# Slot numbers at the end of a block instead of early in the next one (attention and mixture-of-experts layer, one core)

## The chip, the core and the metric
The kernel runs on one core of a Trainium2 chip. The metric is the time of one launch on the device in microseconds (us). The kernel before took 877.64 us (median of 3 runs, 870.29 to 880.09).

## The reference
The input `x` is 16 sequences of 512 tokens with 128 features. Two stages follow one another, each with a residual and a layer norm:

- Attention without softmax: `q = silu(x Wq)`, `k = silu(x Wk)`, `v = x Wv`, 16 heads of 8, a rotary-like product with cosines and sines, `energy = (q k^T) * lower triangle`, `out = energy v`, then `out Wo`, times `sigmoid(x G1 G2)`, a layer norm with gamma and beta, and `x1 = layernorm(x + that)`.
- A feed-forward part on `x1`: a shared expert `silu(x1 sg) * (x1 su) sd`, and 8 routed experts of which each token takes the best 2. For each expert the reference keeps the first 1280 tokens, in the order of tokens, that chose it:

```python
logits = xn @ router_w.T
topk_p, topk_i = jax.lax.top_k(softmax(logits), 2)
order = argsort(~sel, stable=True); dispatch = order[:, :capacity]   # capacity = 1280
xg = xf[dispatch]; eout = (silu(xg @ rg) * (xg @ ru)) @ rd
routed = zeros.at[dispatch].add(eout * w)
```

So a routed token needs a place, a *slot*, in the list of its expert: the number of tokens before it that chose the same expert. Its row is written there (the *dispatch*), and the experts read those lists later.

## The kernel before
The work of the first stage runs in blocks, one for each of the 16 sequences, with two more at the end. In block b, TensorE computes the projections of sequence b+1, the attention of b, the output projection of b-1, and for blocks 2 to 11 the shared expert of sequence b-2 (eight pairs of gate and up, then the down projection early in the next block). All engines follow orders written out by hand in `step(b, par)`; the order of calls is the order in which instructions are issued, and every wait is a counted semaphore (`need`). A wait at the head of an engine's queue holds up all that is behind it.

The blocks come in kinds: `first_blocks` (0 and 1), `with_feed_forward` (2 to 11), `with_spare_pairs` (12 to 14) and `last_block` (15). `DIRECT` is 10 and `B` is 16. `shared_turn(b - 1)` is not None for b from 3 to 12.

The steps that matter here, on VectorE (DVE):

- `read_positions(b)` (L1161, L1162), near the end of a block, reads from PSUM how many tokens chose each expert before each token, and `mean_square(b)` just ahead of it ends with L1127, for which GpSimd (POOL) waits.
- `slots(b, par)` (L1164 to L1179) turns that into `slot`: `seen_f`, `slotv`, `seen`, a copy into `x1`, two products `pick`, a sum `slotf`, and the clipped `slot`. It is nine small instructions.
- `mask_state` (L1038), `mask` (L1029) read energies and states of attention from PSUM. `shared_hidden` (L1057) multiplies gate and up; `hidden_lo` (L1065) makes the low part of the product, with both inputs in SBUF.
- `scale_x1(b - 1, par)` (L1082, L1084) writes the normed rows `x1` of the sequence, four instructions and one for the token numbers. It waits for `rr` of POOL.
- `input_lo` (L1190) and `rows_of_block_lo` (L1195) make the low parts of inputs for TensorE.

In blocks 3 to 11, VectorE begins with `mask_state(b, 0)`, `hidden_lo` 3 and 4, `scale_x1`, `hidden_lo` 5 to 7, `input_lo`, `mask(b, par, 0)` and `mask_state(b, 1)`.

TensorE (PE) begins a block with `states_and_out(0)`, the first three eighths of the down projection, `input_turned` (L1715) and `turn_x1` (L1896), which transposes the `x1` that `scale_x1` has written. Then come `energies(0)` and the rest of the down projection. Block 12 has `turn_x1` later, behind `project(f, 0)`.

POOL does in every block, in this order: `rs` (L521), `rr` (L527), `xb` (L532, an add over 128x512 in SBUF), and then the dispatch (L558): eight indirect DMAs of 128 rows, which wait for `slot`, the token numbers and the routing weights of the block. SyncE issues the loads of x, the copies of Q into the layout by head, and the stores of sums.

Of the kernel before, what the change touches and what calls it, by code (L numbers as in the profile page):

```python
# [55 lines left out]
def build(nc, x, wqk, wvg, g1t, g2, wo, gamma, beta, theta, rwt, rg, ru, rd, sg, su, sd, out):  # L56
# [3 lines left out]
    with ctx:  # L60
# [187 lines left out]
        def need(eng, s, value):  # L248

            if value > 0:  # L250
                eng.wait_ge(s, value)
# [14 lines left out]
        def shared_turn(b):  # L266


            if 2 <= b < DIRECT + 2:
                return b - 2  # L270
            return None
# [684 lines left out]
        def _(dve):  # L956
# [76 lines left out]
            def mask_state(b, k):  # L1033

                if within(b, 0, B - 1) and k < NS:
                    need(dve, pe_S, NS * b + k + 1)
                    need(dve, pe_av, 4 * (b - 1) + (k + 1) // 2 + 1)
                    v.tensor_tensor(SM[:, k], SBK[:, 0:128], headmask[:].rearrange("p t n -> p (t n)"),  # L1038
                                    ALU.mult).then_inc(v_S, 1)
# [10 lines left out]
            def shared_hidden(b, f, q=None):  # L1050

                q = shared_turn(b) if q is None else q
                if q is not None:
                    n = 8 * q + f
                    need(dve, a_sf, n + 1)
                    need(dve, pe_up, n + 1)
                    v.tensor_tensor(sf[:, n % SF], sf[:, n % SF], UB[:], ALU.mult).then_inc(v_h, 1)  # L1057

            def hidden_lo(b, f, q=None):

                q = shared_turn(b) if q is None else q
                if q is not None:
                    n = 8 * q + f
                    need(dve, a_hh, n + 1)
                    v.tensor_tensor(hs_lo[f], sf[:, n % SF], hs_hi[:, f].bitcast(f32), ALU.subtract).then_inc(v_hl, 1)  # L1065
# [10 lines left out]
            def scale_x1(b, buf):  # L1076

                need(dve, g_r2, b)
                need(dve, g_sc, P * (b - 1))
                need(dve, sp_x1b, rows_stored(b - 1))  # L1080
                for c in range(NC):
                    v.tensor_scalar(x1[:, buf, c, 0:D], s1[:, c], mv2[:, c, 0:1], rr[:, buf, 0, c:c + 1],  # L1082
                                    ALU.subtract, ALU.mult).then_inc(v_x1, 1)
                v.tensor_scalar(x1[:, buf, :, D], x1[:, buf, :, D], 2.0 * S, None, ALU.add).then_inc(v_tok, 1)  # L1084
# [44 lines left out]
            def copy_logits(b):  # L1129

                need(dve, pe_lg, b - 1)
                v.tensor_copy(lg[:].rearrange("p c e -> p (c e)"), PB[1][:, 0:8 * NC]).then_inc(v_lg, 1)
# [31 lines left out]
            def slots(b, par):  # L1164

                v.tensor_reduce(seen_f[:], mb[:].rearrange("p c e -> p e c"), AX.X, ALU.add).then_inc(v_P, 1)
                need(dve, v_P, 4 * (b - 2) + 2)
                need(dve, v_pos, b + 1)
                v.tensor_tensor(slotv[:], slotv[:], over[:], ALU.add).then_inc(v_P, 1)
                v.tensor_tensor(seen[:], seen[:], seen_f[:], ALU.add).then_inc(v_M, 1)  # L1170
                need(dve, v_P, 4 * (b - 2) + 3)
                v.tensor_copy(x1[:, par, :, D + 1], ixf[:, 0]).then_inc(v_e0, 1)
                for k in (0, 1):
                    v.tensor_tensor(pick[:, NC * k:NC * (k + 1)], oh[:, NC * k:NC * (k + 1)], slotv[:],
                                    ALU.mult).then_inc(v_M, 1)
                need(dve, v_M, 6 * (b - 2) + 6)
                v.tensor_reduce(slotf[:], pick[:], AX.X, ALU.add).then_inc(v_P, 1)
                need(dve, v_P, 4 * (b - 2) + 4)
                v.tensor_scalar(slot[:, par], slotf[:], float(SLOTS), None, ALU.min).then_inc(v_slot, 1)  # L1179

            def step(b, par):
# [55 lines left out]
                def with_feed_forward():  # L1237

                    mask_state(b, 0)
                    if shared_turn(b - 1) is not None:  # L1240
                        hidden_lo(b - 1, 3)
                        hidden_lo(b - 1, 4)
                        scale_x1(b - 1, par)
                        for f7 in (5, 6, 7):
                            hidden_lo(b - 1, f7)
                    input_lo()
                    mask(b, par, 0)
                    mask_state(b, 1)
                    if shared_turn(b - 1) is not None:
                        slots(b - 1, 1 - par)  # L1250
                    rows_of_block_lo()
                    mask_state(b, 2)
                    if shared_turn(b - 1) is not None:
                        shared_add(b - 3, x1[:, 1 - par, :, 0:D])
                    shared_hidden(b, 0)
                    mask(b, par, 1)
                    mask_state(b, 3)
                    hidden_lo(b, 0)
                    shared_hidden(b, 1)
                    turn(f, fp, 0)  # L1260
                    gate_norm(b)
                    gate_moments(b)
                    mask_state(b, 4)
                    hidden_lo(b, 1)
                    copy_logits(b)
                    shared_hidden(b, 2)
                    mask(b, par, 2)
                    mask_state(b, 5)
                    hidden_lo(b, 2)
                    turn(f, fp, 1)  # L1270
                    shared_hidden(b, 3)
                    turn(f, fp, 2)
                    turn(f, fp, 3)
                    shared_hidden(b, 4)
                    two_best(b)
                    choices(b, par)
                    centre(b)
                    add_input(b)
                    mask_state(b, 6)
                    shared_hidden(b, 5)  # L1280
                    mask(b, par, 3)
                    second_moments(b)
                    shared_hidden(b, 6)
                    mean_square(b)
                    read_positions(b)
                    shared_hidden(b, 7)

                def with_spare_pairs():

                    s0, s1 = spare_turn(b, 0), spare_turn(b, 1)  # L1290
                    mask_state(b, 0)
                    if b == DIRECT + 2:
                        hidden_lo(b - 1, 3)
                        hidden_lo(b - 1, 4)
                        scale_x1(b - 1, par)
                        for f7 in (5, 6, 7):
                            hidden_lo(b - 1, f7)
                    else:
                        scale_x1(b - 1, par)
                    input_lo()  # L1300
                    if b > DIRECT + 2:
                        hidden_lo(b - 1, spare_turn(b - 1, 1), SPARE)
                        shared_hidden(b, s0, SPARE)
                    mask(b, par, 0)
                    mask_state(b, 1)
                    if b == DIRECT + 2:
                        slots(b - 1, 1 - par)
                        rows_of_block_lo()
                    mask_state(b, 2)
                    if b == DIRECT + 2:  # L1310
                        shared_add(b - 3, x1[:, 1 - par, :, 0:D])
                    else:
                        hidden_lo(b, s0, SPARE)
                    turn(f, fp, 0)
                    mask(b, par, 1)
                    mask_state(b, 3)
                    gate_norm(b)
                    turn(f, fp, 1)
                    copy_logits(b)
                    gate_moments(b)  # L1320
                    mask_state(b, 4)
                    if b == DIRECT + 2:
                        shared_hidden(b, s0, SPARE)
                    mask(b, par, 2)
                    mask_state(b, 5)
                    turn(f, fp, 2)
                    turn(f, fp, 3)
                    if b == DIRECT + 2:
                        hidden_lo(b, s0, SPARE)
                    two_best(b)  # L1330
                    choices(b, par)
                    mask_state(b, 6)
                    centre(b)
                    add_input(b)
                    shared_hidden(b, s1, SPARE)
                    mask(b, par, 3)
                    second_moments(b)
                    mean_square(b)
                    read_positions(b)
                    slots(b, par)  # L1340
# [789 lines left out]
```

## Time and profile before

| | before |
|---|---|
| median of 3 runs | 877.64 us |
| lowest, highest | 870.29, 880.09 us |
| the profiled execution: its time | 880.93 us |
| its span | 879.2 us |
| mean granted clock of TensorE in it | 0.965 |
| busy: PE, PEld, DVE, ACT, POOL | 821.2, 669.1, 612.1, 355.4, 390.8 us |

The span is from the first to the last instruction of the profiled execution. "Busy" is the time in which an engine had an instruction under way; PE is the matmuls of TensorE and PEld its weight loads, which overlap. Times in timelines are us from the start of the span.

### The profile page before, as it was taken

How to read it: one execution, taken by the hardware profiler on the slowest of the kernel's cores; microseconds unless marked ns; L12 is line 12 of the kernel's file. 1: busy time of each engine (PE TensorE's matmuls, PEld its weight loads, DVE VectorE, ACT ScalarE, POOL GpSimd, SP SyncE). 2: the span in 40 equal slices, each digit the busy share in tenths (PEclk: the TensorE clock that was granted, in tenths of full speed). 3: DMA queues.
4: the chain of work that ended last, by engine and by line, in shares of the span. 5: the costliest groups of instructions: out<-in, count | busy, mean ns of one | idle time of the engine just before them, and what ended most of it. 6: DMA issues, size and time to landing. Idle time of an engine off the chain costs nothing.

```text
span 879.2 us, 27733 instructions
## 1 busy us (share of the span) xinstructions
PE 821.2 (93%) x11178; PEld 669.1 (76%) x11178; DVE 612.1 (70%) x1945; ACT 355.4 (40%) x744; POOL 390.8 (44%) x363
## 2 busy tenths in 40 slices
PE   5887999999999999999998988979999999999995
PEld 3565777777777777777776766668999999998875
DVE  6465978879797897979788858784544444443675
ACT  6322534445354453544433422122333333232576
POOL 3502141342414224241434354276288777776433
PEclk9986999999999999999999968899999999999998
DMA  4513111111111111111122211031255554433454
GB/s 133 165 39 143 39 40 37 51 53 35 51 38 44 50 37 57 32 49 37 45 69 50 52 44 43 4 97 54 100 97 97 96 94 93 63 49 34 116 152 143
DMA packets 74478, 59.88 MB, mean 68 GB/s; under 512 B 10163, under 2 KB 64234, under 8 KB 74352
## 3 DMA queue, kind: packets, MB, share of 16 engines
q1 hardware_dynamic: 57584, 42.10, 17.2%
q0 software_dynamic: 16768, 16.01, 10.0%
q8 instruction: 89, 1.46, 0.7%
q14 instruction: 37, 0.30, 0.1%
HBM read 23.99 MB, written 28.89 MB: 60 GB/s over the span
## 4 chain that ended last, share of the span: by engine, by line
PE 75%; DVE 11%; issue 7%; POOL 3%; ACT 2%; DMA 1%; DVEq 0%; POOLq 0%; ACTq 0%; SPq 0%
PE bank L1563 6%; PE bank L1565 5%; PE bank L1564 5%; PE energy_and_gate_banks L1563 5%; PE energy_banks L1622 5%; PE bank L2050 4%; PE bank L1665 4%; PE energy_and_gate_banks L1645 4%; PE energy_and_gate_banks L2050 4%; PE energy_and_gate_banks L1565 3%; PE energy_and_gate_banks L1564 3%; PE energy_banks L1563 3%; PE energy_banks L1565 3%; PE energy_banks L1564 3%; PE bank L1907 2%
## 5 line engine op out<-in xcount | busy, mean ns | idle before, releaser
L558 POOL DMA_INDIRECT dispatched_rows<-x,slot x128 | 131.2, 1025 | 114.7 <-DVE slot L1179 75.0
L586 POOL DMA_INDIRECT summed_rows<-VP,goal_i x80 | 123.7, 1546 | 42.2 <-issue 22.7
L527 POOL TENSOR_TENSOR rr<-vq,minus_half 128x8 f32<-128x8 f32 x16 | 26.2, 1640 | 211.3 <-DVE vq L1127 211.3
L903 ACT ACTIVATE sq<-energy_banks 128x512 f32<-128x512 f32 (+1 forms) x96 | 50.6, 527 | 120.1 <-PE energy_banks L1565 119.8
L1057 DVE TENSOR_TENSOR sf<-sf,bank 128x512 f32<-128x512 f32 x88 | 60.4, 686 | 43.3 <-PE bank L1565 40.9
L1029 DVE TENSOR_TENSOR EM<-energy_and_gate_banks,causal 128x512 f32<-128x512 f32 x64 | 44.0, 687 | 35.7 <-PE energy_banks L1645 34.0
L658 ACT ACTIVATE hidden_rounded<-sf 128x512 fp32r<-128x512 f32 x88 | 55.5, 630 | 32.9 <-DVE sf L1057 32.9
L648 ACT ACTIVATE sf<-energy_and_gate_banks 128x512 f32<-128x512 f32 x88 | 52.7, 599 | 37.8 <-PE energy_and_gate_banks L1565 35.0
L621 ACT ACTIVATE sq<-bank 128x512 f32<-128x512 f32 x64 | 38.3, 599 | 60.9 <-PE bank L1565 54.7
L1563 PE MATMUL bank<-xgT_hi,we_hi 128*128 128x512 f32 (+1 forms) x112 | 48.3, 431 | 11.9 <-DVE xgT_lo L1190 9.8
L1622 PE MATMUL energy_banks<-EM,VP 64*32 64x64 f32 x4096 | 59.1, 232 | 0.0
L1665 PEld LDWEIGHTS bank<-VP,Kt 64*64 64x64 f32 x896 | 36.8, 140 | 29.3 <-issue 18.0
L1665 PE MATMUL bank<-VP,Kt 64*64 64x64 f32 x896 | 52.6, 239 | 5.9 <-DVE SM L1038 5.7
L626 ACT ACTIVATE oT<-energy_banks 128x128 f32<-128x128 f32 x64 | 17.8, 278 | 93.4 <-PE energy_banks L1622 92.2
L1645 PEld LDWEIGHTS energy_and_gate_banks<-QM,KT 32*64 32x64 f32 x1024 | 30.9, 137 | 28.1 <-issue 27.8
L1563 PE MATMUL energy_and_gate_banks<-xgT_hi,ws_hi 128*128 128x512 f32 x108 | 50.1, 464 | 2.1 <-DVE xgT_lo L1524 1.3
L1622 PEld LDWEIGHTS energy_banks<-EM,VP 64*32 64x32 f32 x4096 | 47.6, 109 | 5.2
L1645 PE MATMUL energy_and_gate_banks<-QM,KT 32*64 32x128 f32 x1024 | 46.4, 291 | 4.6 <-issue 2.0
L1467 DVE TENSOR_TENSOR he<-sq,bank 128x512 f32<-128x512 f32 (+1 forms) x48 | 28.8, 599 | 26.8 <-PE bank L1565 21.9
L1563 PE MATMUL bank<-xgT_hi,ws_hi 128*128 128x512 f32 x108 | 44.3, 410 | 2.4 <-DVE he L1392 1.9
L1645 PE MATMUL energy_banks<-QM,KT 32*64 32x128 f32 x1024 | 46.3, 292 | 0.0
L1564 PE MATMUL bank<-xgT_lo,we_hi 128*128 128x512 f32 (+1 forms) x112 | 44.2, 395 | 0.0
(238 smaller groups left out, 2271.4 us busy)
## 6 DMA issues: line engine op xcount, KB each, us to landing
QM<-QT SPq DMA_DIRECT2D x256, 32.0 KB, 2.0
dispatched_rows<-empty POOLq DMA_DIRECT2D x8, 655.0 KB
QM<-dispatched_rows SPq DMA_DIRECT2D x8, 655.0 KB, 6.0
xin<-in_x SPq DMA_DIRECT2D x16, 256.0 KB, 2.8
QM<-summed_rows SPq DMA_DIRECT2D x16, 256.0 KB, 2.8
out_x<-QM SPq DMA_DIRECT2D x16, 256.0 KB, 3.2
summed_rows<-empty SPq DMA_DIRECT2D x13, 256.0 KB, 2.1
dispatched_rows<-x,slot POOLq DMA_INDIRECT x128
```

Source lines behind the costliest of these rows:

```text
L558: g.indirect_dma_start(out=xg_d, out_offset=bass.IndirectOffsetOnAxis(ap=slot[:, par, j:j + 1], axis=0), in_=x1[:, par, j % NC, :], in_off ...
L586: g.indirect_dma_start(out=sum_d, out_offset=bass.IndirectOffsetOnAxis(ap=goal_i[:, par, t:t + 1], axis=0), in_=ye[:, par, t, :], in_offse ...
L648: a.activation(sf[:, n % SF], GB[:], ACT.Silu).then_inc(a_sf, 1)
L658: a.activation(hs_hi[:, f], sf[:, n % SF], ACT.Copy).then_inc(a_hh, 1)
L1057: v.tensor_tensor(sf[:, n % SF], sf[:, n % SF], UB[:], ALU.mult).then_inc(v_h, 1)
L1563: t.matmul(dst, w_hi, x_hi, start=True, stop=False)
L1564: t.matmul(dst, w_hi, x_lo, start=False, stop=False)
L1565: return t.matmul(dst, w_lo, x_hi, start=False, stop=True)
L1622: ins = t.matmul(AV2[32 * j:32 * j + 32, s, cols], VP[keys, par, c, 32 * h:32 * h + 32], EM[keys, c % 2, h % 8 // 4, h % 4 // 2 * 4 + h // ...
L1645: ins = t.matmul((EG2, EB2)[r // 2][T * s:T * (s + 1), r % 2, 2 * T * t2:2 * T * (t2 + 1)], KT[rows, par, t2, P * c + T * s:P * c + T * (s ...
L1665: ins = t.matmul(SBK[64 * j:64 * j + 64, T * half:T * half + T], Kt[tok, par, c, P * half + 64 * j:P * half + 64 * j + 64], v_rows(par, c, ...
L2050: ins = t.matmul((OB, SBK)[hp][:, P * c:P * (c + 1)], he[:, hp, f, P * c:P * (c + 1)], wd[:, par, f], start=(f == 0), stop=(f == 3))
```

## The change
VectorE calls `slots(b, par)` as the last step of blocks 2 to 11, instead of `slots(b - 1, 1 - par)` behind `mask_state(b, 1)` in blocks 3 to 12. Ten calls move; nothing is added or removed.

```diff
@@ with_feed_forward() of VectorE @@
                     mask(b, par, 0)
                     mask_state(b, 1)
-                    if shared_turn(b - 1) is not None:
-                        slots(b - 1, 1 - par)
                     rows_of_block_lo()
                     mask_state(b, 2)
@@
                     mean_square(b)
                     read_positions(b)
                     shared_hidden(b, 7)
+                    slots(b, par)
 
                 def with_spare_pairs():
@@
                     if b == DIRECT + 2:
-                        slots(b - 1, 1 - par)
                         rows_of_block_lo()
```

## Rows read from the trace of the kernel before

**Rows 1.** The page, the chain that ended last, by engine.
```profile
PE 75%; DVE 11%; issue 7%; POOL 3%; ACT 2%; DMA 1%; DVEq 0%; POOLq 0%; ACTq 0%; SPq 0%
```

**Rows 2.** The chain of waits: start us, us, what; start of block 7.
```profile
257.50 1.77 DVE xgT_hi L1065
259.27 1.04 DVE x L1082 x4
260.36 0.65 PE bank L1896 x4
```

**Rows 3.** Waits in 100 to 420 us: us in total, times, longest.
```profile
POOL dispatched_rows L558 <- DVE slot L1179: 67.5, 9, 7.6
...
PEld bank L1896 <- DVE x L1082: 3.1, 9, 0.4
```

**Rows 4.** Busy by stretch: PE, PEld, DVE, ACT, POOL, PEclk, DMA share, GB/s.
```profile
257.00:294.70 37.70, 37.33 (x623) 28.94 (x605) 32.03 (x102) 17.66 (x38) 12.36 (x12) 1.00 0.17 44
```

**Rows 5.** Timeline of VectorE, start of block 7: start us, us, instruction.
```profile
256.69 0.28 DVE L1038 TENSOR_TENSOR SM<-bank,headmask 128x128 f32<-128x128 f32 x1
256.89 0.68 DVE L1065 TENSOR_TENSOR we_lo<-sf,hidden_rounded 128x512 fp32r<-128x512 f32 x1
257.49 1.78 DVE L1065 TENSOR_TENSOR xgT_hi<-sf,hidden_rounded 128x512 fp32r<-128x512 f32 x1
259.19 1.11 DVE L1082 TENSOR_SCALAR x<-s,mv,rr 128x128 f32<-128x128 f32 x4
...
264.09 0.20 DVE L1166 TENSOR_REDUCE seen_f<-mb 128x8 f32<-128x32 bf16 x1
...
264.62 0.29 DVE L1174 TENSOR_TENSOR pick<-oh,slotv 128x32 f32<-128x32 f32 x2
...
265.28 0.69 DVE L1195 TENSOR_TENSOR xgT_lo<-x1T,xgT_hi 128x512 fp32r<-128x512 f32 x1
```

**Rows 6.** Timeline of PE, the same stretch.
```profile
259.65 0.60 PE L1715 MATMUL bank<-ident,xin 128*128 128x128 f32 x4
260.36 0.65 PE L1896 MATMUL bank<-ident,x 128*128 128x128 f32 x4
...
268.50 0.50 PE L1563 MATMUL energy_and_gate_banks<-xgT_hi,ws_hi 128*128 128x512 f32 x1
```

**Rows 7.** Timeline of POOL, blocks 7 and 13.
```profile
257.13 1.59 POOL L532 TENSOR_TENSOR xb<-xin,bet 128x512 f32<-128x512 f32 x1
266.21 1.03 POOL L558 DMA_INDIRECT dispatched_rows<-x,slot  x1 [7.49 <-DVE slot L1179]
...
277.24 1.04 POOL L521 TENSOR_TENSOR rs<-ve,minus_half 128x4 f32<-128x4 f32 x1 [0.69 <-DVE ve L1097]
...
479.79 1.27 POOL L532 TENSOR_TENSOR xb<-xin,bet 128x512 f32<-128x512 f32 x1
```

**Rows 8.** Timeline of VectorE, `scale_x1` of two later blocks.
```profile
479.87 2.06 DVE L1082 TENSOR_SCALAR x<-s,mv,rr 128x128 f32<-128x128 f32 x4 [0.16 <-POOL rr L527]
...
585.86 1.29 DVE L1082 TENSOR_SCALAR x<-s,mv,rr 128x128 f32<-128x128 f32 x4 [0.61 <-POOL rr L527]
```

**Rows 9.** Timelines of VectorE (two rows) and PE (two), block 12.
```profile
448.47 1.11 DVE L1082 TENSOR_SCALAR x<-s,mv,rr 128x128 f32<-128x128 f32 x4
...
453.17 0.28 DVE L1038 TENSOR_TENSOR SM<-bank,headmask 128x128 f32<-128x128 f32 x1
454.72 0.60 PE L1896 MATMUL bank<-ident,x 128*128 128x128 f32 x4
455.25 0.45 PE L1665 MATMUL bank<-VP,Kt 64*64 64x64 f32 x8
```

**Rows 10.** Busy by stretch, as in rows 4, in blocks 12 to 15.
```profile
476.80:480.30 3.50, 3.50 (x70) 2.47 (x57) 3.07 (x21) 0.88 (x2) 2.11 (x2) 0.51 0.16 33
470.00:476.80 6.80, 4.96 (x92) 3.65 (x100) 6.63 (x34) 3.17 (x7) 0.00 (x0) 1.00 0.13 25
...
446.70:560.00 113.30, 100.29 (x1976) 77.53 (x1966) 86.28 (x312) 33.17 (x80) 47.74 (x43) 0.85 0.19 48
```

## The prediction
> **What bounds the kernel now.** I read the chain first, then the waits, then one block engine by engine. The chain that ended last is 75% TensorE and 11% VectorE [rows 1]. In blocks 3 to 11 it leaves TensorE at one place: where a block begins, it runs along VectorE, over the second `hidden_lo` and the four instructions of `scale_x1`, and comes back to TensorE at `turn_x1`, L1896 [rows 2]. The waits say the same: nine times, once a block, the weight load of L1896 waits for `x`, 3.1 us in all, 0.34 each [rows 3]. It is a short wait, but one that is already open, so VectorE has no slack there: L1715 ends at 260.25, `x` is written at 260.30, L1896 starts at 260.36 [rows 5, 6]. Apart from this TensorE has work at nearly every moment: 37.33 of 37.70 us, at full granted clock [rows 4].
>
> **What moves.** `slots` runs from its first instruction at 264.09 to the start of the next step at 265.28, which is 1.19 us [rows 5]. Where it stands now, this costs nothing: `rows_of_block_lo` behind it ends at 265.97, and the first gate matmul that reads its result starts at 268.50, 2.5 us later [rows 5, 6]. Taking it away there frees VectorE and speeds up no one, so I put the gain at nothing.
>
> Its new place is behind `shared_hidden(b, 7)`, where now `mask_state(b, 0)` starts at 256.69, and everything from there to `scale_x1` is back to back on VectorE: 256.69, 256.89, 257.49, 259.19 [rows 5]. All of it is queued behind `slots`, and TensorE waits for the last of it.
>
> **What it costs in blocks 3 to 11.** Two terms.
>
> 1. The instructions themselves: +1.19 us ahead of `scale_x1`.
>
> 2. A stall that changes its victim. The `hidden_lo` at 257.49 takes 1.78 us, the one before it 0.68 [rows 5]. That is 1.10 us in which it stands still, and in that time POOL's `xb` runs, from 257.13 for 1.59 us, where it takes 1.27 in block 13 [rows 7]. In block 13 the same `xb` meets `scale_x1`, whose four instructions take 2.06 us in place of 1.11, 0.95 more [rows 5, 8]. So an instruction of VectorE that meets `xb` waits until about 0.13 to 0.24 us before its recorded end. After the change `xb` still starts at 257.13, for `rr` before it hangs on L1127, which doesn't move. But VectorE is now in `slots`: the `pick` products, 0.53 us into it (264.62 less 264.09) [rows 5], come at 257.22. They read two tiles of SBUF, as `hidden_lo` does, and I take them for the new victim: `xb` would end at 257.13 + 1.27 = 258.40, and `pick` go on at 258.16 to 258.27, 0.94 to 1.05 late. I take 1.00. The two `hidden_lo` behind it then find POOL idle and take their 0.60 us from start to start.
>
> `scale_x1` then starts at 256.69 + 1.19 + 1.00 + 0.20 + 0.60 + 0.60 = 260.28 in place of 259.19, 1.09 us later, and TensorE with it. Nine blocks: 9 x 1.09 = 9.8 us.
>
> The trace shows no `pick` beside `xb`, so the stall is bounded from both sides. If such short instructions don't compete, the first `hidden_lo`, at 258.08, is stopped for 0.1 us at most, and a block costs 1.19 - 1.10 + 0.10 = 0.19 us. If `xb` gets in only behind both `pick`, near 257.5, it ends near 258.7 and stops that `hidden_lo` for about 0.5: 0.59 us. Above stand 1.05 for `pick`, and 0.18 more in `scale_x1`, which now has the dispatch beside it: at 585.86 it took 1.29 in place of 1.11 with dispatches under way [rows 8]. That gives 1.32 us. So nine blocks cost 1.7, 5.3 or up to 11.9 us. I stay at 9.8 because `pick` is an instruction of the kind that is stopped in rows 5, and reaches POOL's instruction 0.1 us after its start.
>
> The Trainium skill, "SBUF — State Buffer", section "Who interferes with whom", says that a VectorE instruction with two SBUF inputs and a GpSimd instruction that reads SBUF exclude each other in whole, and that the order of issue decides who waits. The stalled `hidden_lo` and `scale_x1` agree with it. By that rule `pick` is stopped and the sum is 9.8; by the view that only long instructions collide it would be 1.7.
>
> **The tenth call, in block 12.** There `x` is ready at 449.58 and L1896 starts at 454.72; the tightest of the other readers is L1665 at 455.25, for the state masked by 453.45, 1.8 us of slack [rows 9]. A delay of 1.1 to 1.3 us is covered: nothing. If that cover were gone, one block more would cost 1.1.
>
> **The queues that the step is moved past.** The dispatch is POOL's. Its eight indirect DMAs start 0.93 us after `slots` has ended (265.28 to 266.21) [rows 5, 7], so now near 256.69 + 1.19 + 1.00 + 0.93 = 259.8, behind `xb`. They end near 270 and not at 276.5. Behind them is `rs`, which waits 0.69 us for VectorE today [rows 7], so it isn't late now and won't be sooner. What POOL waited for `slot`, 67.5 us over nine blocks [rows 3], is idle time of an engine off the chain; it is worth nothing. SyncE has no instruction that waits for `slot` in these blocks; its loads and copies follow TensorE and VectorE and shift with the block. Semaphore values stay what they were, so no wait is new; only the places change.
>
> Does a later wait give the delay back? It would have to be one on something that doesn't shift. Behind L1896 TensorE waits for results of VectorE and ScalarE that are made from its own, and it has 0.37 us idle in the whole block [rows 4]. So nothing comes back.
>
> **Sum.** Profiled execution: 880.93 + 9.8 = 890.7 us. It lies 3.3 us above the median of the runs shown; against that median it is 877.64 + 9.8 = 887.4 us, 1.1% slower.
>
> **The rivals.**
>
> *A, the stall goes and pays for the step.* `xb` runs beside short instructions and stops none of them; 0.19 to 0.59 us a block, 879.3 to 882.9 us. For it: several of the nine read one tile only, and `xb` may slip in between. Against: both products read two. Chance 0.15.
>
> *B, nothing.* TensorE's delay at L1896 is given back by a wait that rows 4 don't name, or the early dispatch frees something worth as much. 877.6 us. Against it is the 0.37 us idle. Chance 0.08. That the dispatch doesn't start earlier at all, since `xb` stands ahead of it, is ruled out by 258.7 against 266.2 [rows 7]; and it would not change the sum.
>
> *C, faster, by the clock.* From 446.7 to 560.0 us the mean granted clock is 0.85 [rows 10], so some 34 us pass at the lower of its two levels (1.2 in place of 2.4 GHz). The change brings blocks 12 to 15 to another moment, and with a dispatch of block 12 that is over sooner they may keep the full clock. At most half of 34 us, 17, comes back: 877.64 + 9.8 - 17 = 870.4 us. It turns the sign once more than 20 of the 34 us are won. The runs of one and the same kernel lie 9.8 us apart, so something of the sort happens by itself; nothing in the change aims at it. Chance 0.10, of which 0.06 beyond 1%.
>
> *D, dearer, by the clock.* The gap at L1896 grows from 0.34 to 1.4 us. Ahead of the fall at 476.8 TensorE was busy 4.96 of 6.80 us, and then ran 3.5 us at 0.51 [rows 10], about 1.7 us lost. Were that to happen in each of nine blocks, 15 us more: 903 us; in three of them 893. Against it: even with the longer gap TensorE is busy some 37.3 of 38.8 us of a block, and the down projection stands right ahead of the gap. Chance 0.07.
>
> **The numbers.** About 1% (8.8 us) is what a measurement of this kernel can tell from no change. The forecast has 0.60; it lies so close above 1% that I give 0.46 of it to slower and 0.14 to within 1%. A gives 0.14 to within and 0.01 to slower, B 0.08 to within, C 0.06 to faster and 0.04 to within, D 0.07 to slower. Slower 0.54, within 0.40, faster 0.06. The range goes from B's 877.6, rounded down, over A and the forecast's upper bound of 889.5 to D's 893 and a little more, for the spread of medians: 877 to 894. C and the far end of D are left out. Cases of slower and within hold most of the chance; the forecast's own range is 885 to 891.
>
> **What would show it.** In the trace of the changed kernel: the wait of L1896's weight load for `x` near 1.4 us a block, 13 us over nine, in place of 3.1; L1065 on `xgT_hi` back at 0.69 us each; the mean of `pick`, L1174, near 0.7 us in blocks 2 to 11; blocks of 38.9 in place of 37.8 us; POOL's wait for `slot` nearly gone. The second term is wrong if L1174 stays short and a `hidden_lo` is still long. The whole is wrong if L1896 doesn't wait longer, or if the blocks keep their 37.8 us.

## The result and the profile after

The changed kernel takes 889.39 us (median of 10 runs, 886.70 to 891.86), the kernel before 874.80 us in the same job (10 runs, 870.29 to 880.09): the ratio is 1.0167 with a 95% interval of 1.0135 to 1.0199. So the change costs 14.6 us. The profiled execution took 886.8 us with a span of 885.1, against 880.93 and 879.2 before. That pair is only 5.9 us apart, since the one lies at the lower end of its kind and the other above all ten that its median is made from; where the missing 9 us are is said at the end of this section.

Waits of the changed kernel in 100 to 430 us (us in total, times, longest); they answer to [rows 3]. L1894 is `turn_x1`, L1896 before.

```profile
PEld bank L1894 <- DVE x L1082: 14.0, 9, 1.6
POOL dispatched_rows L558 <- DVE slot L1179: 13.8, 9, 1.6
```

The dispatch comes earlier, as was meant: POOL waits 13.8 us for `slot` and no longer 67.5. TensorE pays: its weight load waits 14.0 us for `x` in nine blocks, 3.1 before.

Timeline of VectorE at the start of block 7, the counterpart of [rows 5]:

```profile
262.42 0.20 DVE L1166 TENSOR_REDUCE seen_f<-mb 128x8 f32<-128x32 bf16 x1
...
262.88 1.28 DVE L1172 COPY x<-ixf 128x4 f32<-128x4 f32 x1
264.08 0.28 DVE L1174 TENSOR_TENSOR pick<-oh,slotv 128x32 f32<-128x32 f32 x2
...
264.73 0.29 DVE L1038 TENSOR_TENSOR SM<-bank,headmask 128x128 f32<-128x128 f32 x1
...
265.53 0.69 DVE L1065 TENSOR_TENSOR xgT_hi<-sf,hidden_rounded 128x512 fp32r<-128x512 f32 x1
266.13 1.11 DVE L1082 TENSOR_SCALAR x<-s,mv,rr 128x128 f32<-128x128 f32 x4
```

`slots`, which is eight instructions, takes 2.31 us here (262.42 to 264.73) and not 1.19, since one of them, the copy of four numbers a partition, takes 1.28 us. The second `hidden_lo` is back at 0.69 us, from 1.78. From the first instruction behind `shared_hidden(b, 7)` to `scale_x1` it is 3.71 us (262.42 to 266.13), before 2.50 (256.69 to 259.19): 1.21 us more.

Timelines of PE and POOL in the same stretch, the counterparts of [rows 6, 7]:

```profile
265.38 0.60 PE L1713 MATMUL bank<-ident,xin 128*128 128x128 f32 x4
267.30 0.66 PE L1894 MATMUL bank<-ident,x 128*128 128x128 f32 x4 [1.32 <-DVE x L1082]
```
```profile
262.85 1.28 POOL L532 TENSOR_TENSOR xb<-xin,bet 128x512 f32<-128x512 f32 x1
265.66 1.47 POOL L558 DMA_INDIRECT dispatched_rows<-x,slot  x1 [1.52 <-DVE slot L1179]
...
283.97 1.04 POOL L521 TENSOR_TENSOR rs<-ve,minus_half 128x4 f32<-128x4 f32 x1 [7.56 <-DVE ve L1097]
```

From L1713 to L1894 it is 1.92 us, before 0.71. POOL's `xb` starts 0.03 us ahead of the copy and ends at 264.13, with the copy at 264.16. The dispatch starts 0.28 us behind L1713, where it was 6.56 behind L1715, so 6.3 us sooner in its block, and then POOL has nothing to do for 7.56 us before `rs` (0.69 before): all that was won is idle time.

Busy by stretch, columns as in [rows 4]:

```profile
110.00:113.40 3.40, 3.40 (x10) 2.62 (x9) 2.47 (x5) 0.01 (x1) 2.71 (x3) 0.50 0.12 39
...
227.20:266.10 38.90, 37.37 (x605) 28.82 (x605) 31.95 (x102) 17.64 (x38) 12.48 (x12) 1.00 0.16 44
...
305.00:345.40 40.40, 38.83 (x605) 30.05 (x605) 32.10 (x102) 17.69 (x38) 12.50 (x12) 0.96 0.16 43
462.20:560.00 97.80, 85.37 (x1818) 66.14 (x1802) 78.55 (x289) 32.12 (x76) 44.86 (x42) 0.91 0.22 53
```

From one `scale_x1` to the next it is 38.8 to 39.1 us in place of 37.8 to 38.2. Three of the nine take 40.4 to 41.0 us: in those the granted clock stands at 0.50 for 3.4 us, from 110.0, 151.0 and 308.0 us on, each 1.9 us behind the start of `turn_x1`. The kernel before has no such stretch in blocks 3 to 11. In blocks 12 to 15 it is the other way round in this pair, 0.91 against 0.85 [rows 10], or some 18 us at the lower clock against some 34, and that gives 7.8 us back: from the start of `scale_x1` in block 12 to the end of the span it is 422.9 us after (462.21 to 885.1) and 430.7 before (448.47 to 879.2). The mean granted clock of the kernel before goes from 0.958 to 0.980 over the 63 executions of it that ran beside the experiments, so the spans of two single executions say little of the change. I compare the starts of `scale_x1` in blocks 3 and 12:

| kernel | `scale_x1` of block 3, of block 12 | between | lower clock there |
|---|---|---|---|
| before | 107.49, 448.47 | 340.98 | none |
| changed | 106.90, 462.21 | 355.31 | three times 3.4 us |

Of the 14.3 us between the two, 9.5 are the queue's: nine times 1.05 us, by which an undisturbed block is longer (38.91 on average against 37.86). The other 4.8 us are the clock's, 1.6 in each of the three disturbed blocks. That holds for this pair of executions; how the 14.6 us of the medians divide is taken up behind the experiments.

### The profile page after: what moved, and what is told of

Same layout as the page of the kernel before. It is cut to its first block and busy times, and to the rows that moved or that the text cites. A ratio compares the mean times of both kernels' runs of the same rounds, so it can differ in the third digit from the quotient of the medians.

```text
span 885.1 us, 27733 instructions
## 1 busy us (share of the span) xinstructions
PE 817.4 (92%) x11178; PEld 666.4 (75%) x11178; DVE 613.7 (69%) x1945; ACT 355.6 (40%) x744; POOL 391.9 (44%) x363
## 5 line engine op out<-in xcount | busy, mean ns | idle before, releaser
L558 POOL DMA_INDIRECT dispatched_rows<-x,slot x128 | 135.9, 1062 | 55.0 <-issue 37.9
L521 POOL TENSOR_TENSOR rs<-ve,minus_half 128x4 f32<-128x4 f32 x16 | 16.7, 1042 | 116.9 <-DVE ve L1097 116.9
L1620 PE MATMUL energy_banks<-EM,VP 64*32 64x64 f32 x4096 | 56.8, 229 | 0.0
L1038 DVE TENSOR_TENSOR SM<-bank,headmask 128x128 f32<-128x128 f32 x112 | 32.0, 286 | 30.3 <-PE bank L1663 30.3
```

The source lines that it names most:

```text
L558: g.indirect_dma_start(out=xg_d, out_offset=bass.IndirectOffsetOnAxis(ap=slot[:, par, j:j + 1], axis=0), in_=x1[:, par, j % NC, :], in_off ...
L1620: ins = t.matmul(AV2[32 * j:32 * j + 32, s, cols], VP[keys, par, c, 32 * h:32 * h + 32], EM[keys, c % 2, h % 8 // 4, h % 4 // 2 * 4 + h // ...
```

## The experiments

Theory Q: all of the loss comes from VectorE's queue ahead of `scale_x1`, in two terms (the instructions of `slots`, and what changes in the stall beside `xb`) and a consequence of them, a gap of TensorE behind which the clock falls at times. Theory P: the earlier dispatch itself costs, by what POOL does beside VectorE. Every ratio is to the kernel before in the same job, with its 95% interval.

**1. `slots` early in the next block, behind `scale_x1`.** In the changed kernel:

```diff
-                    slots(b, par)              # end of block b
@@ head of block b, b = 3 to 12
                         scale_x1(b - 1, par)
+                        slots(b - 1, 1 - par)
```

> slots(b-1) stands early in the next block again, but right behind scale_x1 instead of behind mask_state(b, 1); so it comes 5 us earlier than in the kernel before and out of the way of turn_x1. Theory Q (the loss is the queue of VectorE ahead of scale_x1): the wait of L1896's weight load for x is back at 0.3 us a block, the second hidden_lo takes 1.78 us again, and the time is that of the kernel before, 0 to 1 us off, 14 us under the changed kernel. Theory P (the earlier dispatch costs, by POOL's work beside VectorE's): the dispatch starts near 263 rather than 266, so a part of the 14 us stays, 3 us or more.

Measured: 876.86 us, 1.0005 (0.9975 to 1.0035). Its waits in 100 to 430 us, and VectorE's timeline:

```profile
POOL dispatched_rows L558 <- DVE slot L1179: 33.2, 9, 3.8
...
PEld bank L1895 <- DVE x L1082: 3.0, 9, 0.4
```
```profile
255.94 1.78 DVE L1065 TENSOR_TENSOR xgT_hi<-sf,hidden_rounded 128x512 fp32r<-128x512 f32 x1
257.64 1.11 DVE L1082 TENSOR_SCALAR x<-s,mv,rr 128x128 f32<-128x128 f32 x4
...
258.74 0.20 DVE L1166 TENSOR_REDUCE seen_f<-mb 128x8 f32<-128x32 bf16 x1
```

The whole loss is gone though the dispatch starts 4 us sooner in its block than in the kernel before. As Q says. From block 3 to block 12 it is 339.6 us (106.58 to 446.17), 1.4 less than before. A cost of P of 3 us would still be just inside the interval, whose upper end is 3.1 us, so the next run asks P alone.

**2. `slots` at the end, the dispatch held back.** In the changed kernel, on POOL:

```diff
                     need(gp, a_tw, b - 1)
+                    if within(b, 2, 11):
+                        need(gp, v_mask, 8 * (b + 1) + 2)
```

> The changed kernel, but in blocks 2 to 11 POOL starts the dispatch only when VectorE has done mask(b+1, 0), near the time at which it started in the kernel before. slots stays at the end of the block. Theory Q: nothing of the loss goes, 14 to 15 us over the kernel before, the gap at turn_x1 stays at 1.3 us. Theory P: the dispatch is where it was, so the loss shrinks to 10 us or less.

Measured: 889.99 us, 1.0130 (1.0075 to 1.0184). Waits in 100 to 430 us, and the first dispatch of a block on POOL:

```profile
POOL dispatched_rows L560 <- DVE EM L1031: 61.2, 8, 7.7
...
PEld bank L1896 <- DVE x L1084: 13.8, 9, 1.6
```
```profile
269.59 1.03 POOL L560 DMA_INDIRECT dispatched_rows<-x,slot  x1 [7.65 <-DVE EM L1031]
```

The dispatch is late again and the loss is what it was: 13.8 us of waits for `x`, and a median within 1 us of the changed kernel's. The interval, 6.6 to 16.1 us, also holds the 10 us that P expected; the trace decides. From block 3 to block 12 it is 352.4 us (107.82 to 460.26), 11.5 more than before, with blocks of 38.9 us as in the changed kernel and one fall of the clock. P is refuted.

**3. More work of VectorE behind `slots`.** In the changed kernel:

```diff
                     slots(b, par)
+                    for k in range(6):
+                        v.bn_stats(idle_out[:, k], zeros[:])
```

> The changed kernel with six bn_stats of a 128x128 tile more (1.2 us of VectorE, one SBUF input each, result unused) behind slots in blocks 2 to 11. Theory Q with no slack: another 1.2 us a block in front of scale_x1, 9 times, 10.5 to 11 us more by the queue alone, so 25 us over the kernel before, and more than that if the longer gap (2.5 us) brings more falls of TensorE's clock. A rival, that some of a delay is taken up by other waits of the block: less than 8 us more.

Measured: 915.31 us, 1.0439 (1.0380 to 1.0499). Waits and busy time, 100 to 440 and 446 us:

```profile
PEld bank L1897 <- DVE x L1083: 21.7, 8, 2.7
```
```profile
100.00:446.00 346.00, 321.47 (x4947) 247.64 (x4946) 274.43 (x892) 144.84 (x304) 114.48 (x93) 0.95 0.15 40
```

25.9 us more than the changed kernel. The six instructions take 1.17 us a block, 10.5 us in nine. From block 3 to block 12 it is 378.4 us (107.86 to 486.23), 23.1 more than in the changed kernel; the 12.6 beyond the 10.5 I put down to the clock. Its mean is 0.95 over the 346 us shown, so about 35 us passed at the lower level there, and no block is under 41.5 us. With the 4.8 that the changed kernel loses, that makes some 17 us lost by the clock in these nine blocks. The rival, less than 8 us more, is out.

**4. The gap filled.** In the changed kernel, on TensorE:

```diff
                 if 3 <= b <= 11:
+                    for k in range(9):
+                        t.transpose(PB[1][:, 0:P], ident[:], ident[:])
                     need(pe, v_x1, 4 * (b - 1))
```

> The changed kernel, but in blocks 3 to 11 TensorE makes nine transposes of the identity (results overwritten) just ahead of turn_x1, so that the 1.3 us in which it waits for x hold work of 1.2 us. The chain isn't longer: x comes when it came. Theory Q with a share for the clock: the three short stretches at the lower clock behind turn_x1 (near 110, 151 and 308 us in the changed kernel) are gone, about 4.7 us, and what stays over the kernel before is the queue's 9.8 us. If the clock has no part in the loss behind turn_x1: 14 to 15 us as in the changed kernel.

Measured: 888.60 us, 1.0145 (1.0100 to 1.0189). Timeline of PE, and busy time:

```profile
263.64 1.15 PE L1894 MATMUL bank<-ident 128*128 128x128 f32 x9
265.13 0.66 PE L1899 MATMUL bank<-ident,x 128*128 128x128 f32 x4 [0.34 <-DVE x L1082]
```
```profile
108.00:458.00 350.00, 343.91 (x5525) 268.28 (x5523) 288.20 (x910) 159.51 (x333) 113.87 (x100) 1.00 0.16 42
```

From block 3 to block 12 the clock is at full level throughout, and `scale_x1` goes from 108.06 to 458.47: 350.4 us, 9.4 more than before, in place of 14.3. So in the trace the queue's share stands alone, and it is near the sum of 9.8 that the prediction made. The medians can't tell: 12.0 us over the kernel before, with an interval from 8.8 to 16.6 that holds both 9.4 and 14.3. Nor is the clock higher over whole executions: its mean is 0.968 in the six of this kernel and 0.968 in the twelve of the changed one.

**5. The stall taken away: `xb` ahead of `rr`.** In the changed kernel, on POOL:

```diff
+                if within(b, -1, 14):      # xb, was behind rr
+                    ...
                 if within(b, 1, B):
                     need(gp, v_ve, 2 * b)
                     g.tensor_tensor(rr[:, 1 - par], ...)
-                if within(b, -1, 14):
-                    ...
```

> The changed kernel with one step of POOL moved: xb is made ahead of rr in every block, as soon as add_input is done, where VectorE has instructions with one SBUF input only. If the stall is the second half of the loss: the copy L1172 in slots, 1.28 us now, takes 0.17; scale_x1 starts 1.1 us earlier against shared_hidden(b, 7), L1894 waits 0.3 to 0.5 us and no longer 1.3; the short stretches at the lower clock in blocks 3 to 11 are gone. 875 to 879 us, 10 to 14 under the changed kernel. If the copy waits for something other than xb (rr, or the write itself): it stays at 1.28 us and the time at 889.

Measured: 871.56 us, 0.9921 (0.9896 to 0.9947), 3.4 us below what was expected. The rows of one line show its count and shortest, median and longest duration in ns; first the changed kernel, then this one and its wait in 100 to 430 us:

```profile
L1172 DVE COPY x<-ixf x16: 157/1282/1296, 103.6 to 601.6; 128x4 f32<-128x4 f32 x16
```
```profile
L1172 DVE COPY x<-ixf x16: 170/172/173, 102.9 to 587.1; 128x4 f32<-128x4 f32 x16
...
PEld bank L1894 <- DVE x L1082: 4.1, 9, 0.5
```

The copy waited for `xb` and nothing else. With the stall gone, 1.1 us a block, it is 340.5 us from block 3 to block 12 (105.05 to 445.52), with no lower clock there: the time of the kernel before, in which `slots` stood elsewhere and the stall was there. The end of the block isn't quite free as a place for `slots` even so, as experiment 8 shows: with the same edit and the old place it is 338.2 us.

**6. Which instruction is stopped: the copy last.**

```diff
-                v.tensor_copy(x1[:, par, :, D + 1], ixf[:, 0]).then_inc(v_e0, 1)
                 for k in (0, 1):
                     v.tensor_tensor(pick...)
 ...
                 v.tensor_scalar(slot[:, par], ...).then_inc(v_slot, 1)
+                v.tensor_copy(x1[:, par, :, D + 1], ixf[:, 0]).then_inc(v_e0, 1)
```

> The changed kernel, with the copy L1172 (one SBUF input) as the last instruction of slots. The step of the prediction was that the pick products (two SBUF inputs) would be stopped by xb; in the changed kernel the copy just ahead of them was, and nothing showed what pick alone would do. If pick is stopped as predicted: one of the two takes 1.1 to 1.3 us, and the time stays at 889. If short products with two inputs pass beside xb: pick stays at 0.18 us, the copy meets the rest of xb for at most 0.6 us, and the kernel takes 880 to 885 us.

Measured: 889.34 us, 1.0142 (1.0101 to 1.0183), the changed kernel's time. VectorE at the start of block 7:

```profile
262.45 1.39 DVE L1173 TENSOR_TENSOR pick<-oh,slotv 128x32 f32<-128x32 f32 x2
```

The two `pick`, 0.28 us before, take 1.39: with the copy out of the way they are stopped for 1.1 us. So what the prediction said of `pick` was right of it, and whichever of them comes first pays.

**7. `turn_x1` later on TensorE**, in the changed kernel:

```diff
                         input_turned()
-                        turn_x1(b, par)
                         energies_and_state(0)
+                        turn_x1(b, par)
```

> The changed kernel, with turn_x1 of TensorE behind energies_and_state(0) in blocks 3 to 11; VectorE and POOL as in the changed kernel, so scale_x1 is as late as there. energies(0) and state take about 0.9 us, which fill the wait. Theory Q: the wait of turn_x1 falls from 1.3 to 0.4 us a block, 8 us back, and with it the 4.7 us of lower clock: 876 to 880 us. If VectorE is the bound by itself in these blocks and turn_x1 only where it shows: TensorE waits as long at a later place, and the time stays near 889.

Measured: 876.93 us, 0.9994 (0.9966 to 1.0021). Its wait in 100 to 430 us:

```profile
PEld bank L1894 <- DVE x L1082: 4.0, 9, 0.5
```

The delay of VectorE is all there and costs nothing: 339.6 us from block 3 to 12 (105.88 to 445.45). So the loss is not VectorE's load as such, but the place at which TensorE asks for `x`.

**8. The kernel before with `xb` early.** The same edit as in 5.

> The kernel before with xb ahead of rr. The second hidden_lo falls from 1.78 to 0.69 us, so scale_x1 is 1.1 us earlier, but TensorE can use only 0.2 us of it, since input_turned ends where it ended: 1.6 us over nine blocks. In blocks 13 to 15 scale_x1 no longer meets xb (2.05 us to 1.1), 0.9 us each where TensorE waits for it: 2 us more. 872 to 875 us. If nothing waits for either: 876 us as the kernel before.

Measured: 869.69 us, 0.9911 (0.9882 to 0.9941), by the ratio 8 us below the kernel before, and 2 under the lowest that was expected. Timelines of VectorE, POOL and PE at the start of block 7:

```profile
253.32 0.68 DVE L1065 TENSOR_TENSOR xgT_hi<-sf,hidden_rounded 128x512 fp32r<-128x512 f32 x1
253.92 1.11 DVE L1082 TENSOR_SCALAR x<-s,mv,rr 128x128 f32<-128x128 f32 x4
```
```profile
246.94 1.28 POOL L528 TENSOR_TENSOR xb<-xin,bet 128x512 f32<-128x512 f32 x1 [10.75 <-DVE s L1111]
251.35 1.65 POOL L532 TENSOR_TENSOR rr<-vq,minus_half 128x8 f32<-128x8 f32 x1 [3.13 <-DVE vq L1127]
```
```profile
255.48 0.60 PE L1715 MATMUL bank<-ident,xin 128*128 128x128 f32 x4
255.91 0.27 PE L1896 MATMUL bank<-ident,x 128*128 128x128 f32 x1
```

`xb` now runs where VectorE reads one tile of SBUF at a time, the `hidden_lo` takes 0.68 us, `x` is written 0.9 us before TensorE wants it (253.92 + 1.11 = 255.03, against 255.91), and L1896 follows L1715 with no wait. From block 3 to 12 it is 338.2 us (103.48 to 441.68), 2.8 less than before. In blocks 12 to 15 the waits of L1896 for `x` fall from 6.7 to 4.9 us. About 5 of the 8 us go with the clock, by an estimate explained in the next section: its mean is 0.974 over these twelve executions and 0.969 over the 29 of the kernel before in the same job. Why it is higher these runs don't show.

**9. Both edits together**, first in the kernel before, then in the changed one.

> The kernel before with xb ahead of rr and turn_x1 behind energies_and_state(0). With xb early alone TensorE no longer waits for x in blocks 3 to 11 (no row of L1896 in its waits there), so a later turn_x1 has nothing to hide: 869 to 871 us, no difference from xb early alone. If a later turn_x1 makes rows_of_block_lo or the logits late: 1 to 5 us slower than that.

> The changed kernel (slots at the end of the block) with both. With xb early alone it is 2 us slower than the kernel before with xb early (871.56 to 869.69), which I put down to the 1.19 us of slots of which 0.9 find slack: 0.3 us a block. turn_x1 behind energies(0) gives 0.9 us of slack more, so the place of slots costs nothing: 869 to 871 us. If the 2 us come from the early dispatch instead (POOL beside scale_x1): they stay, 871 to 873 us.

Measured: 869.70 us, 0.9915 (0.9884 to 0.9945), and 868.10 us, 0.9878 (0.9838 to 0.9918). In the kernel before, the later `turn_x1` adds nothing to the early `xb`, as expected. With both edits no difference between the two places of `slots` can be told, as the intervals overlap; 868.10 us is 1 under what was expected. All four kernels with `xb` early are by their ratios 7 to 11 us below the kernel before, and by their medians 18 to 21 below the changed one, which ran in another job. Which of the four is best these runs don't tell.

## Why the prediction came out as it did

- **Where TensorE waits, and that `slots` delays it: as forecast.** The wait of L1896 grew from 3.1 to 14.0 us (13 was written), the blocks went from 37.8 to 38.9 us (38.9 was written), and moving either `slots` (experiment 1) or `turn_x1` (experiment 7) undoes it.
- **Term 1, the 1.19 us of `slots`: as forecast.** 2.31 us less the stall of 1.11 is 1.20.
- **Term 2, the stall, named the wrong instruction.** It was put on `pick`; the copy L1172, 0.07 us ahead of it, was stopped instead. I took reading two tiles of SBUF for the mark of what is stopped, and the copy reads one. The size was nearly right, 1.11 for 1.00, so the term is +0.01 us and not -0.10, and `scale_x1` came 1.21 us later and not 1.09. (The 0.18 us more for `scale_x1` beside the dispatch, in the upper bound, did not come: it kept its 1.11 us.) The trace of the kernel before had one hint: `scale_x1` also reads one tile, and it was stopped in block 13 [rows 8]. The prediction counted it for the rule on two inputs, which it doesn't fall under. The Trainium skill says in "VectorE: DVE Perf Modes", section "Mode 2×_2P — use both read ports for one tensor", that a copy or tensor_scalar whose source and destination are in SBUF, with an even outermost size, uses both read ports. The Trainium skill's "SBUF — State Buffer", section "Who interferes with whom", adds that a VectorE instruction in such a mode and a GpSimd instruction contend, and whichever comes second waits. By these two the copy competes as the products do, and the trace agrees, with its 1.28 us.
- **"Nothing comes back" was off by 0.16 us a block, and so was the gain of nothing for the old place.** L1894 starts 1.21 us later after L1713, yet an undisturbed block is 1.05 us longer (38.91 on average against 37.86 for blocks 5 to 12). In block 7 the difference lies in one group of 64 short products just ahead of the first gate matmul, before and then after:

```profile
267.53 1.04 PE L1622 MATMUL energy_banks<-EM,VP 64*32 64x64 f32 x64
```
```profile
274.48 0.86 PE L1620 MATMUL energy_banks<-EM,VP 64*32 64x64 f32 x64
```

  The gate matmul behind it starts at 268.50 before, 0.97 us after the group's start, and at 275.26 after, 0.78 us after it. In experiment 1, where `slots` has left its old place too, it is about 0.8 us as well, and a block is 0.15 us shorter than before. Why the group takes less I haven't found. Taken together, the queue costs 9.4 to 9.5 us against a sum of 9.8.
- **The sum lacked a term, the clock.** It was rival D, with a chance of 0.07 and a price of 15 us if it struck in all blocks and 5 in three. It struck in three of nine, for 4.8 us, so that the forecast's case and D's came true together, where they had been set side by side. The sum of 9.8 us is two thirds of the 14.6 measured. That 9.8 and 4.8 make 14.6 shows nothing, since the 4.8 are from one execution, whose whole span was only 5.9 us longer.
- **How the medians divide is in part open.** A stretch at the lower clock loses about half its length, so an execution's span times (1 - its mean granted clock) is an estimate of what the lower clock cost it. On average it is 28.5 us for the changed kernel (12 executions), and 23.2, 27.2 and 25.0 for the kernel before in the three jobs of the experiments (17, 29 and 17). The rest of the span is 858.6 us against 851.2, 849.3 and 850.8. So 7 to 9 us of the loss are there whatever the clock does, and 1 to 5 go with it. With the gap filled (experiment 4) the two are 28.7 and 858.8 us, as in the changed kernel: the falls in blocks 3 to 11 are gone from the one trace, but over six executions, in another job than the changed kernel's, nothing of the clock's part came back. That the falls behind the gap make up the rest of the 14.6 us is not shown. Only with the longer gap of experiment 3 is the clock's part clear in the executions too: 45.7 us.
- **The argument against D failed.** It went by the busy share of a whole block, 37.3 of 38.8 us. That share says nothing of the stretch around the gap, where short transposes stand ahead of it, and transposes, energies of 32 rows and states behind it; a gap of 1.3 us there had a fall behind it in three of nine blocks. The kernels of experiments 2 and 6 have the same gap: one fall in nine blocks, and three, in the same blocks as here.
- **Block 12, and nothing gained by the earlier dispatch: as forecast.** In block 12 `x` is written at 463.32 and L1894 starts at 467.21 without a wait. Experiments 1, 2 and 7 leave no room for a gain or cost of the dispatch beyond their intervals. POOL's wait for `slot` did not quite go, 1.5 us a block: by the prediction's own times 1.4 was left between the end of `xb` (258.40) and the dispatch (259.8).
- **The level.** The forecast of 887.4 was made from a median of 877.64 of three runs; ten gave 874.80. So 887.4 lies near 889.4 in part because the base was 2.8 us too high.

## What to carry to other kernels

Before a step is moved to where an engine "has time", look at what is queued behind it there: 1.2 us of work of VectorE off the path became 1.2 us on it in each of nine blocks. And the early start that was bought was POOL's, which nobody waited for. When an instruction takes 1.1 us more than its like, look at what GpSimd does at that moment: here the kernel with one add of GpSimd moved was 8 us faster than the kernel before, of which some 5 go with a higher clock; no place of `slots` by itself made it faster.

## What the runs showed that I had not expected

- An instruction on four numbers a partition can take 1.28 us in place of 0.17, when GpSimd has begun an add over 128x512 0.03 us earlier. Small instructions aren't exempt.
- The clock of TensorE fell to its lower level behind gaps of 1.3 us, in seven of 27 blocks (the changed kernel and those of experiments 2 and 6), and in all nine when the gap was 2.5 us. From 1.3 to 2.5 us the falls cost 12 to 13 us more, and the added work itself 10.5. The seven kernels whose waits at this place are 0.5 us or less (the kernel before and those of experiments 1, 5, 7, 8 and 9) had a single such stretch in blocks 3 to 11 between them, in 63 blocks.
- Of the 2.31 us that `slots` takes at its new place, 1.11 are a stall that is no new cost: before, a `hidden_lo` had it, also ahead of `scale_x1`, for 1.10 us. The two lost times are the same though one instruction is four times as long as the other; in block 13 it was 0.95 us, on `scale_x1`.
- Not every GpSimd instruction with inputs in SBUF stops VectorE's. In the changed kernel:

```profile
261.25 1.64 POOL L527 TENSOR_TENSOR rr<-vq,minus_half 128x8 f32<-128x8 f32 x1 [15.17 <-DVE vq L1127]
```
```profile
262.65 0.19 DVE L1169 TENSOR_TENSOR slotv<-slotv,over 128x32 f32<-128x32 f32 x1
```

  `rr` reads two tiles of SBUF and is under way until 262.89, as far as recorded spans of POOL go. L1169 of `slots`, with both inputs in SBUF too, starts beside it and takes the same 0.19 us as in the kernel before, where POOL is idle then. By the rule that the prediction cites it would have been stopped; here the measurement decides.
